# Eight buffers for gathered rows, lists numbered and gathered further ahead, and a first stage that waits per kind of transfer

## The chip, the cores and the metric

The kernel runs on one core of a Trainium2 chip. The metric is the device time of one execution in microseconds (us). The core has TensorE (PE), VectorE (DVE), ScalarE (ACT), GpSimd (POOL) and SyncE (SP), each with its own instruction queue; they meet only through semaphores. SP issues plain DMA transfers, GpSimd the indirect ones (gathers and scatters by a list of row numbers).

## The reference, cut to what matters

A transformer block over 512 tokens (8 sequences of 64) of width 512: attention over a long masked context, causal self attention, and a mixture of experts with 64 experts of which each token takes 8.

```python
# x: 512 tokens x 512; ctx: 8 x 1601 x 512, mask: 8 x 1601
x = x + xattn(layernorm(x), ctx, mask)       # scores, masked softmax, readout of ctx
x = x + attn(layernorm(x), w_qkv, w_out)     # 16 heads, causal
h = layernorm(x)
top_vals, top_idx = top_k(softmax(h @ router_w.T), 8)     # normalised to sum 1
out = 0
for e in range(64):                          # I = 128
    g, u = split(h @ gate_up[e].T)
    out += (silu(g) * u) @ down[e].T * weight_of(e)
x = x + out + sigmoid(h @ shared_expert_gate.T) * shared(h)
```

## The kernel before, in words

**First stage (lines 209 to 650).** The context attention goes over four tiles `j` of 128 tokens (two sequences each). Of each sequence's context only the chunks that the mask keeps take part, four at most in the straight path (`FEW` = 4); more are handled behind a branch (`further`), which isn't taken with these inputs. Chunks 0 and 1 are always needed (`SURE` = 2) and are loaded by SP (`load_sure`), chunks 2 and 3 by indirect DMAs of GpSimd (`load_kept`), once as columns for the scores (part 0) and once as rows for the readout (part 1). Each kind and part has its semaphore. `scores(j)` makes the scores of all four chunks after `wait_chunks(pe, j, 0)`, which waits for both kinds; `attend(j)` does the same for the readout with part 1. TensorE's order is scores(0), and then for each tile the branch, scores(j+1) and attend(j).

**Items (lines 1025 to 1722).** The experts are worked off as 65 items, one for each expert and one spare for an expert with more than 112 tokens. An item gathers the rows of its tokens (up to `SL` = 112) from `tokens` in DRAM to `gathered`, TensorE turns them (`turn`, line 1182), multiplies by the gate and up weights (`gate_up`, line 1203), and by the down weights (`down`, line 1210); the result `eo` is scattered to `rows` in DRAM (line 1172). In the step of item m TensorE does gate and up of m, down of m-1 and the turning of m+2. ScalarE prepares the down weights of m+1, makes the silu of m, copies the output of m-1 to one of four buffers `eo`, and copies the turned rows of m+2, in this order.

The row numbers of an item come in two ways. Items 0 to 33 and the spare one (item 54) are found by a comparison on VectorE (`pick_item`) and a small product on TensorE (`index_item`). Meanwhile VectorE makes sorted lists of all experts, a part in every second item, and reads them at item 28 (`LISTING`); from item 34 (`PICKED`) on the numbers are copied from the list. Both end in `number_item`, which writes `idx` and, in the step of item m, does item m+5.

GpSimd gathers item n+6 (`AHEAD`) and then scatters item n, in one queue. A gather waits for its numbers and for its buffer: `gathered` has four (`GB`), so gather n needs item n-4 turned. ScalarE's copy to `eo` waits for the scatter of four items before. SP loads the weights of item n into one of 16 places once item n-16 has been multiplied.

Of the kernel before, what the change touches and what calls it, by code (L numbers as in the profile page):

```python
# [14 lines left out]
P = 128  # L15
# [7 lines left out]
def build_program(nc, x, ctx_both, mask, consts, w_qkv, w_out, w_router, w_shared, w_expert, out, tokens, rows):  # L23
# [24 lines left out]
    GB, EB, DB = 4, 4, 4  # L48
# [3 lines left out]
    with ExitStack() as st:  # L52
# [34 lines left out]
        gathered = sb("gathered", [P, GB, D])  # L87
# [121 lines left out]
        with ExitStack() as ph:  # L209
# [103 lines left out]
            def wait_chunks(pe, j, part):  # L313
                pe.wait_ge(ld_sure[part][j % 2], 16 * SURE * HB * (j // 2 + 1))
                pe.wait_ge(ld_kept[part][j % 2], 16 * (FEW - SURE) * HB * (j // 2 + 1))
# [15 lines left out]
            with nc.Block() as block:  # L331
# [198 lines left out]
                def _(pe):  # L530
# [33 lines left out]
                    def scores(j):  # L564
# [3 lines left out]
                        wait_chunks(pe, j, 0)  # L568
                        for c in range(FEW):
                            for k in range(KD):  # L570
# [29 lines left out]
                    def attend(j):  # L600
# [25 lines left out]
                        wait_chunks(pe, j, 1)  # L626
# [9 lines left out]
                        for c in range(1, FEW):  # L636
                            for half in range(HB):
                                ins = sum_chunk(j, half, probT[:, j % 2, c], cbuf[j % 2][:, half, c, D:2 * D],
                                                False, c == FEW - 1)
# [385 lines left out]
        with ExitStack() as ph:  # L1025
# [17 lines left out]
            idx = sbp("idx", [SL, GROUP, 2], I32)  # L1043
            keys = sbp("keys", [E, 2, T])
# [22 lines left out]
            PICKED = LISTING + 6  # L1067
            ovb_ready, route_ready, w_step = semp("ovb_ready"), semp("route_ready"), semp("w_step")
# [4 lines left out]
            ld_g = [semp(f"ld_g{u}") for u in range(GB)]  # L1073
# [91 lines left out]

            def gather(b, u, slots):
                return nc.gpsimd.indirect_dma_start(  # L1167
                    gathered[0:slots, b], None, tokens, bass.IndirectOffsetOnAxis(ap=idx[0:slots, u, 0:1], axis=0),
# [11 lines left out]
            def turn(b, g):  # L1180
                for k in range(KD):
                    ins = nc.tensor.transpose(bank[:, b, k * SL:(k + 1) * SL], gathered[0:SL, g, k * P:(k + 1) * P],  # L1182
# [46 lines left out]
            OV_U, OV_G, OV_AT = GROUP - 1, GB - 1, 2 * NCOL  # L1229
# [26 lines left out]
            with nc.Block() as block:  # L1256
# [40 lines left out]
                def _(pool):  # L1297
# [9 lines left out]
                    def gather_item(n, u):  # L1307
                        pool.wait_ge(idx_ready, n + 1)
                        at_least(pool, sT_done, n - GB + 1)
                        move(gather, u % GB, u, ld_g[u % GB])  # L1310
# [6 lines left out]
                    TURNS = (PIPED - AHEAD) // GROUP  # L1317
                    HEAD = PIPED - AHEAD - TURNS * GROUP
                    for n in range(FRONT):
                        gather_item(n, n % GROUP)  # L1320
                    overflow_items(pool, ov_step)
                    for n in range(FRONT, AHEAD):
                        gather_item(n, n % GROUP)
                    for n in range(HEAD):
                        gather_item(n + AHEAD, (n + AHEAD) % GROUP)
                        scatter_item(n, n % GROUP)
# [464 lines left out]
```

## Time and profile before

| what | value |
|---|---|
| median of 3 runs | 400.48 us (400.29 to 401.45) |
| the profiled execution | 399.79 us |
| its span, first to last instruction | 398.1 us |
| mean granted TensorE clock | 0.986 |
| TensorE products busy | 353.0 us (89%) |
| VectorE, ScalarE, GpSimd busy | 226.4, 183.7, 176.2 us |
| chain that ended last | TensorE 33%, DMA 17% (gathers 12%) |

A row of the timeline begins with its start and its length in us, then engine, line, operation, tile written and tiles read, shapes, and how many instructions it merges; in brackets stands the engine's idle time ahead of it and what ended it. A row of a source line gives the count, the shortest, median and longest duration in ns, and the first and last start in us; "DMA to landing" is counted from the start of the issuing instruction. A row of a table by stretches gives the stretch, its length, busy time with count for PE, PEld, DVE, ACT and POOL, the granted TensorE clock (1.00 is full), the share of the DMA engines and GB/s. A small q behind an engine means its sequencer; "issue" means that no releaser was found. Numbers behind "L" are lines of the kernel before.

### The profile page before, as it was taken

Reading aid. Unit: us, or ns where it says so; the run is one execution under the profiler, and the core shown is the slowest. Engines: PE = TensorE matmul, PEld = TensorE weight load, DVE = VectorE, ACT = ScalarE, POOL = GpSimd, SP = SyncE. Lnnn points to the kernel's source line nnn. Section 1 sums busy time; section 2 is a strip of 40 time slices with the busy share of each in tenths; the row PEclk is TensorE's granted clock in tenths of the full one; section 3 lists DMA queues with packets and bytes.
Section 4 is the critical chain, followed back from the end, with each engine's and each line's share of the span. In section 5 each row is a group of like instructions: output and inputs, shape, how many; then the busy total and the mean of one; then the engine's idle time right before and its main releaser. Section 6 shows DMA issues by size and latency. Waiting matters only on the chain.

```text
span 398.1 us, 8574 instructions
## 1 busy us (share of the span) xinstructions
PE 353.0 (89%) x2884; PEld 267.6 (67%) x2885; DVE 226.4 (57%) x618; ACT 183.7 (46%) x364; POOL 176.2 (44%) x191
## 2 busy tenths in 40 slices
PE   2358896989998999899899999999999999999966
PEld 2356462334547565699799988887878779999522
DVE  3601332222558465688588988764445457764675
ACT  9313054121534317355356655555556556679200
POOL 0777750040000001356466766556757656775300
PEclk9999998999999999899899999999999999999999
DMA  7897656079961931169889999999989972326994
GB/s 234 272 328 245 200 184 244 20 216 423 417 199 24 410 126 39 56 207 322 276 300 336 334 340 314 324 320 332 341 294 326 314 285 82 86 79 185 342 399 180
DMA packets 34992, 99.05 MB, mean 249 GB/s; under 512 B 9449, under 2 KB 9577, under 8 KB 34810
## 3 DMA queue, kind: packets, MB, share of 16 engines
q1 hardware_dynamic: 21978, 77.47, 55.0%
q0 software_dynamic: 12960, 20.89, 16.2%
q8 instruction: 30, 0.49, 0.5%
q14 instruction: 24, 0.20, 0.1%
HBM read 97.61 MB, written 17.01 MB: 288 GB/s over the span
## 4 chain that ended last, share of the span: by engine, by line
PE 33%; DMA 17%; issue 5%; DVE 3%; POOL 2%; ACT 1%; POOLq 0%; DVEq 0%
PE bank L1203 19%; DMA gathered<-tokens,idx 12%; PE bank L1210 6%; PE bank L1182 4%; DMA rows<-eo,idx 3%; DMA places<-rows 2%; PE bank L1156 1%; DVE dn_lo L1513 1%; PE bank L1626 1%; POOL rows L1172 1%; POOL gathered L1167 1%; PE bank L1597 1%; DVE hid L1503 0%; ACT sil L1576 0%; DVE hid_hi L1506 0%
## 5 line engine op out<-in xcount | busy, mean ns | idle before, releaser
L1203 PE MATMUL bank<-slotT,places 128*128 128x112 f32 x1008 | 127.6, 281 | 0.0
L1167 POOL DMA_INDIRECT gathered<-tokens,idx x65 | 65.2, 1003 | 127.0 <-DVE idx L1163 100.4
L1203 PEld LDWEIGHTS bank<-slotT,places 128*128 128x128 f32 x1008 | 120.0, 195 | 0.0
L1172 POOL DMA_INDIRECT rows<-eo,idx x65 | 71.1, 1094 | 26.7 <-issue 17.9
L1503 DVE TENSOR_TENSOR hid<-sil,bank 128x112 f32<-128x112 f32 x65 | 17.6, 271 | 60.8 <-ACT sil L1576 58.7
L1581 ACT ACTIVATE eo<-bank 112x512 f32<-112x512 f32 x65 | 38.9, 598 | 28.0 <-PE bank L1210 28.0
L1182 PEld LDWEIGHTS bank<-ident,gathered 112*128 112x128 f32 x260 | 29.1, 142 | 23.4 <-DMA gathered<-tokens,idx 16.1
L1182 PE MATMUL bank<-ident,gathered 112*128 112x112 f32 x260 | 37.2, 266 | 7.3 <-DMA gathered<-tokens,idx 6.3
L1513 DVE TENSOR_TENSOR dn_lo<-places,dn_hi 128x512 fp32r<-128x512 f32 x63 | 43.1, 685 | 0.0
L1576 ACT ACTIVATE sil<-bank 128x112 f32<-128x112 f32 x65 | 17.2, 264 | 51.7 <-PE bank L1203 51.7
L1586 ACT ACTIVATE slotT<-bank 128x448 f32<-128x448 f32 x65 | 35.1, 540 | 11.1 <-PE bank L1182 10.7
L1571 ACT ACTIVATE dn_hi<-places 128x512 fp32r<-128x512 f32 x63 | 39.6, 628 | 0.0
L1210 PE MATMUL bank<-dn_hi,hid_hi 128*112 128x512 f32 x65 | 30.4, 467 | 0.5 <-DVE hid_lo L1508 0.5
L884 PE MATMUL bank<-xT,places 128*128 128x512 f32 x64 | 28.2, 594 | 0.0
L1210 PE MATMUL bank<-dn_hi,hid_lo 128*112 128x512 f32 x65 | 25.6, 394 | 0.0
L1210 PE MATMUL bank<-dn_lo,hid_hi 128*112 128x512 f32 x65 | 25.5, 393 | 0.0
L308 POOL DMA_INDIRECT cbuf<-in_ctx_both,ctx_row x16 | 17.3, 1080 | 14.4 <-DVE anyv L475 9.0
L1145 DVE TENSOR_TENSOR pick<-slot,posp 128x448 bf16<-128x448 bf16 x34 | 20.8, 614 | 0.9 <-DVE over_slot L1432 0.9
L884 PEld LDWEIGHTS bank<-xT,places 128*128 128x128 f32 x64 | 11.9, 190 | 13.9 <-issue 13.9
L1508 DVE TENSOR_TENSOR hid_lo<-hid,hid_hi 128x112 fp32r<-128x112 f32 x65 | 18.0, 276 | 2.2
L308 POOL DMA_INDIRECT places<-in_ctx_both,ctx_row x16 | 16.0, 1000 | 5.6 <-issue 4.6
L1626 PE MATMUL bank<-places,xT 128*128 128x512 f32 x32 | 14.7, 602 | 4.0 <-DMA places<-rows 4.0
(235 smaller groups left out, 487.8 us busy)
## 6 DMA issues: line engine op xcount, KB each, us to landing
places<-in_w_expert SPq DMA_DIRECT2D x63, 768.0 KB, 7.7
places<-rows SPq DMA_DIRECT2D x7, 1024.0 KB, 9.8
cbuf<-in_ctx_both SPq DMA_DIRECT2D x16, 256.0 KB
places<-in_ctx_both SPq DMA_DIRECT2D x16, 256.0 KB, 3.8
places<-in_w_qkv SPq DMA_DIRECT2D x1, 2048.0 KB, 8.3
last<-in_w_expert SPq DMA_DIRECT2D x2, 768.0 KB, 12.7
gathered<-tokens,idx POOLq DMA_INDIRECT x65, 6.7
rows<-eo,idx POOLq DMA_INDIRECT x65, 7.2
```

The source lines that it names most:

```text
L308: nc.gpsimd.indirect_dma_start(cbuf[j % 2][:, half, c, part * D:(part + 1) * D], None, ctx_rows, bass.IndirectOffsetOnAxis(ap=ctx_row[:, p ...
L884: ins = nc.tensor.matmul(bank[:, 4 + n % 2], wqkv_sb[:, k, g * P:(g + 1) * P], xT[:, k], start=(k == 0), stop=(k == KD - 1))
L1145: return nc.vector.tensor_tensor(pick[:, b], slot1[:].unsqueeze(1).broadcast_to([P, NT, SL]), posp[:, :, col].broadcast_to([P, NT, SL]), A ...
L1167: return nc.gpsimd.indirect_dma_start(gathered[0:slots, b], None, tokens, bass.IndirectOffsetOnAxis(ap=idx[0:slots, u, 0:1], axis=0), boun ...
L1172: return nc.gpsimd.indirect_dma_start(rows, bass.IndirectOffsetOnAxis(ap=idx[0:slots, u, 1:2], axis=0), eo[0:slots, b], None, bounds_check ...
L1182: ins = nc.tensor.transpose(bank[:, b, k * SL:(k + 1) * SL], gathered[0:SL, g, k * P:(k + 1) * P], ident[0:SL, 0:SL])
L1203: ins = nc.tensor.matmul(bank[:, 2 + b, half * SL:(half + 1) * SL], gate_w(w, half, k), slotT[:, b, k], start=(k == 0), stop=(k == KD - 1))
L1210: ins = nc.tensor.matmul(bank[0:SL, lead], h[:, b], w[:, d], start=(n == 0), stop=(n == 2))
L1513: nc.vector.tensor_tensor(dn_lo[:, u % DB], down_w(place(q, m + 1)), dn_hi[:, u % DB], ALU.subtract).then_inc(dn_ready, 1)
L1571: nc.scalar.activation(dn_hi[:, u % DB], down_w(place(q, m + 1)), ACT.Copy).then_inc(dn_hi_ready, 1)
L1581: nc.scalar.activation(eo[:, u % EB], bank[0:SL, 4 + u % 2], ACT.Copy).then_inc(eo_ready, 1)
L1586: nc.scalar.activation(slotT[:, u % 2], bank[:, u % 2, 0:KD * SL].rearrange("p (k s) -> p k s", k=KD), ACT.Copy).then_inc(sT_ready, 1)
```

## The change

Eight buffers hold gathered rows, four in `gathered` and four in `gathered_too`, which ScalarE clears at the start of the items (a tile that exists only there). Two buffers share a semaphore, so a gather now also waits until the gather of four items before has landed. From item 28 on, list items are numbered eight steps ahead and gathered nine items ahead, where it was five and six; up to there nothing moves. The spare item's picking, product and numbering move three steps up. The loop of GpSimd over groups of 16 is written out. In the first stage TensorE waits for SP's chunks before chunk 0 and for GpSimd's before chunk 2.

```diff
-    GB, EB, DB = 4, 4, 4
+    GB, EB, DB = 8, 4, 4
-        gathered = sb("gathered", [P, GB, D])
+        gathered = sb("gathered", [P, GB // 2, D])
-            def wait_chunks(pe, j, part):
-                pe.wait_ge(ld_sure[part][j % 2], 16 * SURE * HB * (j // 2 + 1))
-                pe.wait_ge(ld_kept[part][j % 2], 16 * (FEW - SURE) * HB * (j // 2 + 1))
+            def wait_chunks(pe, j, part, c):
+                if c == 0:
+                    pe.wait_ge(ld_sure[part][j % 2], 16 * SURE * HB * (j // 2 + 1))
+                if c == SURE:
+                    pe.wait_ge(ld_kept[part][j % 2], 16 * (FEW - SURE) * HB * (j // 2 + 1))
...
+            gathered_too = sbp("gathered_too", [P, GB // 2, D])
+            FURTHER = 3
-            ld_g = [semp(f"ld_g{u}") for u in range(GB)]
+            ld_g = [semp(f"ld_g{u}") for u in range(GB // 2)]
+            def rows_in(b):
+                return gathered[:, b] if b < GB // 2 else gathered_too[:, b - GB // 2]
...
                     def gather_item(n, u):
                         pool.wait_ge(idx_ready, n + 1)
                         at_least(pool, sT_done, n - GB + 1)
-                        move(gather, u % GB, u, ld_g[u % GB])
+                        at_least(pool, ld_g[u % (GB // 2)], n // (GB // 2) * 16)
+                        move(gather, u % GB, u, ld_g[u % (GB // 2)])
...
                     overflow_items(pool, ov_step)
+                    pool.wait_ge(turned_ready, 5)
                     for n in range(FRONT, AHEAD):
                         gather_item(n, n % GROUP)
-                    for n in range(HEAD):
-                        gather_item(n + AHEAD, (n + AHEAD) % GROUP)
-                        scatter_item(n, n % GROUP)
-                    with pool.Fori(0, TURNS) as q:
-                        for m in range(GROUP):
-                            gather_item(q * GROUP + (HEAD + m + AHEAD), (HEAD + m + AHEAD) % GROUP)
-                            scatter_item(q * GROUP + (HEAD + m), (HEAD + m) % GROUP)
-                    for n in range(PIPED - AHEAD, PIPED):
+                    gathered_to = AHEAD
+                    for n in range(PIPED):
+                        ahead = n + (AHEAD if n < LISTING else AHEAD + FURTHER)
+                        while gathered_to <= min(ahead, PIPED - 1):
+                            gather_item(gathered_to, gathered_to % GROUP)
+                            gathered_to += 1
                         scatter_item(n, n % GROUP)
...
-                        if exists(q, m + 5):
+                        if item(q, m) <= LISTING and exists(q, m + 5):
                             number_item(q, m + 5)
-                        if exists(q, m + 6) and by_pick(item(q, m + 6)):
+                        if item(q, m) > LISTING and exists(q, m + 5 + FURTHER):
+                            number_item(q, m + 5 + FURTHER)
+                        if item(q, m) + 6 + FURTHER == SPARE:
+                            pick_item(q, m + 6 + FURTHER)
+                        if exists(q, m + 6) and item(q, m + 6) < PICKED:
                             pick_item(q, m + 6)
...
                         if item(q, m) == LISTING:
                             read_lists()
+                            for n in range(PICKED, PICKED + FURTHER):
+                                number_item(q, n - q * GROUP)
...
                     nc.scalar.activation(ssil[:], bank[:, 2], ACT.Silu).then_inc(sh_sil, 1)
+                    nc.scalar.activation(gathered_too[:].rearrange("p b d -> p (b d)"),
+                                         ident[:, 0:1].broadcast_to([P, GB // 2 * D]), ACT.Copy, scale=0.0
+                                         ).then_inc(turned_ready, 1)
```

## Rows read from the trace of the kernel before

**Rows 1.** Timeline of TensorE's turnings, items 33 to 51, and two later ones.
```profile
269.95 0.60 PE L1182 MATMUL bank<-ident,gathered 112*128 112x112 f32 x4 [0.29 <-DMA gathered<-tokens,idx]
...
328.35 0.55 PE L1182 MATMUL bank<-ident,gathered 112*128 112x112 f32 x4
...
340.10 0.55 PE L1182 MATMUL bank<-ident,gathered 112*128 112x112 f32 x4
340.48 1.95 PE L1203 MATMUL bank<-slotT,places 128*128 128x112 f32 x16
...
342.96 0.55 PE L1182 MATMUL bank<-ident,gathered 112*128 112x112 f32 x4
```
**Rows 2.** Landing of the gathers of line 1167, from 262 to 300 us.
```profile
DMA to landing us min/median/max: 6.4/7.2/8.8
```
**Rows 3.** Timeline of TensorE, scores of tile 0 and start of tile 1.
```profile
22.02 1.98 PE L573 MATMUL bank<-cbuf,xT 128*64 128x128 f32 x16 [4.41 <-DMA cbuf<-in_ctx_both,ctx_row]
...
25.44 1.06 PE L573 MATMUL bank<-cbuf,xT 128*64 128x128 f32 x16
...
27.25 0.24 PE L578 MATMUL bank<-mneg,selw 104*64 104x128 bf16 x2
29.88 1.09 PE L573 MATMUL bank<-places,xT 128*64 128x128 f32 x16 [2.39 <-issue]
```
**Rows 4.** Sequencer rows of TensorE: the first wait and the branches.
```profile
L314 PEldq EVENT_SEMAPHORE  x1: 51/51/51, 19.4 to 19.4; - x1
...
L286 PEldq COMPARE_BRANCH  x12: 214/381/4097, 26.2 to 67.1; - x12
```
**Rows 5.** Timeline of the first stage, and landing of line 308's gathers.
```profile
28.30 1.00 POOL L308 DMA_INDIRECT cbuf<-in_ctx_both,ctx_row  x1 [1.16 <-PE bank L578]
...
50.19 1.09 PE L573 MATMUL bank<-places,xT 128*64 128x128 f32 x16 [0.50 <-DMA places<-in_ctx_both]
...
DMA to landing us min/median/max: 3.3/3.7/5.4
```
**Rows 6.** Timeline of ScalarE's clearing copies and of the items' start.
```profile
2.10 3.71 ACT L397 ACTIVATE cbuf<-rsum 128x2048 f32<-128x2048 f32 x2
...
162.15 0.55 ACT L1586 ACTIVATE slotT<-bank 128x448 f32<-128x448 f32 x1 [3.89 <-PE bank L1182]
...
164.25 1.11 POOL L1167 DMA_INDIRECT gathered<-tokens,idx  x1 [3.25 <-DVE idx L1163]
```
**Rows 7.** Timeline of GpSimd around item 28.
```profile
262.60 1.00 POOL L1167 DMA_INDIRECT gathered<-tokens,idx  x1 [1.29 <-DVE idx L1163]
263.90 0.99 POOL L1172 DMA_INDIRECT rows<-eo,idx  x1 [0.30 <-issue]
265.83 1.00 POOL L1167 DMA_INDIRECT gathered<-tokens,idx  x1 [0.94 <-DVE idx L1369]
267.96 0.97 POOL L1172 DMA_INDIRECT rows<-eo,idx  x1 [1.13 <-DVE idx L1369]
```
**Rows 8.** Timeline of TensorE at item 9's turning, and a stretch behind it.
```profile
191.54 0.60 PE L1182 MATMUL bank<-ident,gathered 112*128 112x112 f32 x4 [1.85 <-DMA gathered<-tokens,idx]
...
192.16 3.50 PE L1203 MATMUL bank<-slotT,places 128*128 128x112 f32 x16
...
192.00:194.00 2.00, 2.00 (x16) 2.00 (x15) 1.63 (x5) 1.06 (x2) 0.55 (x1) 0.61 0.99 347
```
**Rows 9.** Landing of the scatters of line 1172, from 262 to 300 us.
```profile
DMA to landing us min/median/max: 6.6/7.4/8.5
```
**Rows 10.** Timeline of ScalarE's output copies of items 28 and 32.
```profile
263.55 0.60 ACT L1581 ACTIVATE eo<-bank 112x512 f32<-112x512 f32 x1 [0.43 <-PE bank L1210]
...
276.19 0.60 ACT L1581 ACTIVATE eo<-bank 112x512 f32<-112x512 f32 x1 [0.42 <-PE bank L1210]
```
**Rows 11.** Busy time by stretches, late gathers and a load without gathers.
```profile
262.00:327.00 65.00, 60.45 (x463) 52.05 (x462) 30.55 (x105) 37.73 (x80) 41.52 (x40) 1.00 0.92 320
...
90.00:104.00 14.00, 14.00 (x105) 6.20 (x111) 3.67 (x3) 4.14 (x6) 0.00 (x0) 1.00 1.02 421
```

More of the change, by code:

```diff
@@ L567, in scores @@
                             pe.wait_ge(exp_ready, j - 1)
-                        wait_chunks(pe, j, 0)
                         for c in range(FEW):
+                            wait_chunks(pe, j, 0, c)
                             for k in range(KD):
@@ L625, in attend @@
                         pe.wait_ge(pT_copied, j + 1)
-                        wait_chunks(pe, j, 1)
+                        wait_chunks(pe, j, 1, 0)
                         for half in range(HB):
@@ L636, in attend @@
                         for c in range(1, FEW):
+                            wait_chunks(pe, j, 1, c)
                             for half in range(HB):
@@ L1164, in slot_numbers @@
                                                float(NONE), ALU.add, ALU.add).then_inc(done, 1)
+            def rows_in(b):
+                return gathered[:, b] if b < GB // 2 else gathered_too[:, b - GB // 2]
             def gather(b, u, slots):
                 return nc.gpsimd.indirect_dma_start(
-                    gathered[0:slots, b], None, tokens, bass.IndirectOffsetOnAxis(ap=idx[0:slots, u, 0:1], axis=0),
+                    rows_in(b)[0:slots], None, tokens, bass.IndirectOffsetOnAxis(ap=idx[0:slots, u, 0:1], axis=0),
                     bounds_check=T - 1, oob_is_err=False)
@@ L1181, in turn @@
                 for k in range(KD):
-                    ins = nc.tensor.transpose(bank[:, b, k * SL:(k + 1) * SL], gathered[0:SL, g, k * P:(k + 1) * P],
+                    ins = nc.tensor.transpose(bank[:, b, k * SL:(k + 1) * SL], rows_in(g)[0:SL, k * P:(k + 1) * P],
                                               ident[0:SL, 0:SL])
@@ L1228, in build_program @@
             FRONT = 3
-            OV_U, OV_G, OV_AT = GROUP - 1, GB - 1, 2 * NCOL
+            OV_U, OV_G, OV_AT = GROUP - 1, FRONT, 2 * NCOL
             SUM_BANK = (0, 1, 6, 7)
@@ L1316, in _ @@
                     AHEAD = 6
-                    TURNS = (PIPED - AHEAD) // GROUP
-                    HEAD = PIPED - AHEAD - TURNS * GROUP
                     for n in range(FRONT):
@@ L1692, in step @@
                             n, u = item(q, m + 2), (m + 2) % GROUP
-                            pe.wait_ge(ld_g[u % GB], fours(q, m + 2) * 16 + 16)
+                            pe.wait_ge(ld_g[u % (GB // 2)], fours(q, m + 2) * 16 + 16)
                             at_least(pe, sT_ready, n - 1)
@@ L1701, in step @@
                             nc.tensor.transpose(bank[0:SL, 6, 0:E], listed[:], ident[0:E, 0:E]).then_inc(route_done, 1)
-                        if exists(q, m + 5) and by_pick(item(q, m + 5)):
+                        if item(q, m) + 5 + FURTHER == SPARE:
+                            index_item(q, m + 5 + FURTHER)
+                        if exists(q, m + 5) and item(q, m + 5) < PICKED:
                             index_item(q, m + 5)
```

## The prediction

> **What bounds the kernel now.** I read the summary page first: TensorE is busy for 89% of the span, and the chain that ended last is mostly TensorE with one large foreign piece, the gathers. The change touches two stretches, so I then read the timeline of each. From 22 to 80 us (context attention) TensorE's queue runs almost without a hole, so what delays its first product delays everything behind it. From 164 to 369 us the 65 items run: gate and up product of item m, down product of m-1, turning of the gathered rows of m+2. Where nothing is late an item takes 2.87 us without the slot-picking product (340.10 to 342.96 [rows 1]). From the turning of item 33 at 269.95 to that of item 51 at 328.35 lie 18 items and 58.40 us, 3.24 each; 19 such turnings stand there and eleven name a gather as what they waited for, as the first does [rows 1]. 18 x 2.87 is 51.7, so **6.7 us** are lost to late gathers. They are late because a gather is issued about 7 us before TensorE wants it and lands 7.2 us (median, 8.8 at most) after its issue [rows 2].
>
> **First stage: waits per kind.** Before, the product of the first two context chunks (fetched by SP) also waited for the last two (fetched by GpSimd). It began at 22.02 after 4.41 us of idleness [rows 3]. TensorE's queue passed the combined wait for SP's chunks at 19.4 and took 51 ns for it, so they had landed; the register loads ahead of it end there, so 19.5 is the earliest start [rows 4]. The first two chunks took from 22.02 to 25.44, 3.42 us; the next two end at 27.49 (27.25 + 0.24), 2.05 later [rows 3]. Whether the first are slow because they follow a pause the rows don't tell; I keep 3.42. New: 19.5 + 3.42 = 22.92, by which time GpSimd's have landed (22.02), + 2.05 = 24.97 for the end: **2.5 us** earlier. Bounds: 3.4 if all run at the quick pace (the last pair then starts at 22.02), 0.8 if all run at the slow one (19.5 + 6.84 = 26.3) and a landing is late by half a us.
>
> Does all behind it move? Next is a branch, which the queue reaches at 26.2, before the products end, and TensorE starts again at 29.88 [rows 3, 4]. The branch takes no data, so it moves with the queue, but it falls into the time when the loads are thickest: I take off 0.3, at worst 1.0. SP's and GpSimd's next loads wait for the same products, so they move too (GpSimd by at most 0.9, its wait of 1.16 less the usual 0.3) [rows 5]. GpSimd issues one gather in 1.30 us and each lands in at most 5.4; its chunks of later tiles are now wanted 1.8 us or more after SP's, which covers the 1.6 us by which GpSimd then lags. Tile 3's first wait, 0.50 us on an SP load at 50.19, keeps its size, since that load hangs on the same products [rows 5]. For the later tiles the split wait brings nothing. **Stage 1: -2.5 + 0.3 = -2.2 us.**
>
> **Costs put at nothing.** The new clearing of the second half of the buffers is one ScalarE copy of 2048 columns; such a one takes 1.85 us (3.71 for two) and stands in ScalarE's idle 3.89 us ahead of 162.15 [rows 6]. Without that cover it would cost its 1.85. GpSimd's gather 3 now waits for it, but that gather is issued at 164.25 in any case [rows 6]. The unrolled GpSimd loop removes register work and its branch; 0.8 us of the idle 1.13 ahead of the store at 267.96 may be such a refill [rows 7], hidden behind items before and after. VectorE's numbering of three more items at item 28 is three small copies that no longer stand in later items; gather 33 goes ahead of them. Items 0 to 33 are issued as before: the losses there stay, such as the 1.85 us at 191.54 [rows 8].
>
> **Gathers nine ahead.** From item 34 on a gather is issued some 8.6 us earlier (3 x 2.87), so its lead becomes 15 us against 8.8 at most, and the 6.7 us go. What takes their place?
> *The junction.* At item 28 GpSimd issues gathers 34, 35, 36 and 37 in a row before it scatters item 28 (store 28). Each instruction with its pause is 1.30 us (262.60 to 263.90 [rows 7]). After gather 33 (262.60) and store 27 (263.90): 34 at 265.2, 35 at 266.5, 36 at 267.8. Gather 37 waits for the new condition, that gather 33 has landed, at 269.9 (its row is the turning at 269.95), plus 0.9 from release to start, as in the row at 265.83: 270.8. Store 28, queued behind it, starts at 272.1 instead of 267.96, and lands after 7.4 [rows 9] at 279.5. ScalarE needs that before it can copy item 32 into the same one of four output buffers. It would do so at 275.7 (276.19 in the old row [rows 10], less the waits gone by then), so it stands 3.8 us, and with it the copy of item 35's turned rows behind it: ready at 280.9 (0.60 and 0.55 for the two copies, rows of the kind in [rows 6, 10], and a pause) where TensorE wants it at 279.0. TensorE loses **2.0 us**. Bounds: 0 if the store lands in 5.4 or less, 3.1 if in 8.5. Store 29 starts at 274.7, 30 at 277.3, 31 at 279.9; their landings meet an already delayed ScalarE, and nothing is added.
> *The DMA engines.* At 3.24 us an item their share is 0.92 with 320 GB/s; the highest share sustained is 1.02 [rows 11]. So an item needs 0.92 x 3.24 / 1.02 = 2.92 us of them while weights are loaded, up to item 46 or so. 13 items x 0.05 is **0.7 us**. Less if TensorE lives on the weights already there (16 places): 0. More at a share of 1.00, 2.98 an item: 1.4.
> **Items: -6.7 + 2.0 + 0.7 = -4.0 us.**
>
> **Sum.** -2.2 - 4.0 = -6.2. The profiled execution took 399.79 us (span 398.1): 393.6. The runs' median is 0.7 above it, so I say **394.3**.
>
> **Rivals.**
> A. *The stall at the junction slows TensorE's clock too.* Ahead of 191.54 it idled 1.85 us, and from 192 to 194 its granted clock was 0.61: of its two levels, 1.2 and 2.4 GHz, mostly the lower. The gate and up product took 3.50 us, against 1.95 at 340.48 [rows 1, 8]. Against it: after 2.39 us of idleness at 29.88 sixteen products took 1.09, as quick as the 1.06 at 25.44 [rows 3]. Price 1.5: 395.8. 20%.
> B. *No stall and no DMA limit.* The store lands sooner, or ScalarE's slack takes it: 394.3 - 2.7 = 391.6. 15%.
> C. *Stores set the pace, and it may end slower.* Output buffers come back after: 3.0 us from the end of the copy to the store's start (264.15 to 267.96, less the extra 0.83), L to land, 0.6 for the next copy, once in four items [rows 7, 10]. With L = 7.4 that is 2.75 us an item, hidden. With L = 8.8 it is 3.1: 17 items x 0.23 = 3.9 in place of the 2.7 above: 395.5. If the fuller queue makes L 10.2 us the period is 3.45 and 17 x 0.58 = 9.9 us: 401.5. From about that point the kernel is slower; at L = 11 it is 404.9. For it: gathers and stores share one queue, and DMA share is 0.92 already. Against it: the number of transfers per us hardly grows, for GpSimd can't issue faster than one in 1.30. 7% that part of this lands at 396 to 399, 5% for slower.
> The Trainium skill, DMA: Bandwidth & Descriptors, section Queues, rings and completion order, says that each DMA engine goes round robin between the queues with work, a packet at a time. By that rule a store behind four gathers gets a turn only after theirs, each against one of the weight loads, which is how C would come about; no row here shows such a backlog.
> D. *Only one half works.* If the slow start or the branch eats the first gain: 396.5 (7%). If items go on at 3.24 because DMA, not issue time, limits them: 398.3 (8%); against it, the weights never made TensorE wait.
> E. *Nothing moves*, within 0.3% (1.2 us, what a measurement of this kernel tells from no change): 4%.
> My forecast has the rest, 34%, from 393.0 to 395.4.
>
> **Range and chances.** Faster by over 0.3%, below 399.3: forecast, A, B, D and most of C, 0.87; the same 0.07 (E and the tops of C and D); slower 0.06. Below 391.3 lies the outer half of B, above 397.8 the worst of C and D with E: 2 in 10 together, so 391.3 to 397.8.
>
> **What would show it.** The first context product starts near 19.5, and everything from 30 to 264 us lies 2 to 3 us earlier, the phase of items among it. Turnings of items 34 to 51 name no gather and stand 2.87 to 2.95 apart. In the items' stretch four GpSimd gathers follow one another, the fourth after a pause for a landing; then ScalarE's output copy of item 32 names a store's landing, and TensorE idles about 2 us once. I am wrong if the start at 19.5 brings no earlier 29.88, if output copies wait for stores again and again, or if gathers then take over 10 us to land.

## The result and the profile after

| | before | after |
|---|---|---|
| median of 20 runs each, taken in turn | 399.48 us | 395.77 us |
| profiled execution (its span) | 399.79 us (398.1) | 396.45 us (394.7) |

The ratio of the runs is 0.9927, 95% interval 0.9904 to 0.995: faster by 0.7%. A second series of 12 runs gave a median of 396.53 against 398.86 and a ratio of 0.9944 (0.9906 to 0.9982). The forecast was 394.3, with 391.3 to 397.8 as its range. Ratios leave disturbed runs out and medians don't, so the two need not agree to the last tenth.

In the changed kernel the names of the lines are: turning L1191 (before L1182), gate and up product L1212 (L1203), gather L1176 (L1167), scatter L1181 (L1172), output copy L1597 (L1581), copy of turned rows L1602 (L1586), context scores L576 (L573).

Two groups of the summary page (section 5) changed most: busy time, mean, then the engine's idle time just before and what ended it.

```profile
L1212 PE MATMUL bank<-slotT,places 128*128 128x112 f32 x1008 | 125.6, 278 | 4.5 <-ACT slotT L1602 4.5
...
L1597 ACT ACTIVATE eo<-bank 112x512 f32<-112x512 f32 x65 | 38.8, 597 | 47.4 <-DMA rows<-eo,idx 26.7
```

The copy of an output into its buffer now stands 26.7 us for the landing of a scatter. No row of before has such a wait. TensorE in turn stands 4.5 us for ScalarE. Lateness of gathers has not gone either: the chain that ended last (section 4) holds gathers for 6% and 4% and scatters for 5% of the span, against 12% and 3% before.

**First stage.** TensorE's timeline answers [rows 3]; behind it stand its sequencer's branches, which answer [rows 4].

```profile
19.34 1.98 PE L576 MATMUL bank<-cbuf,xT 128*64 128x128 f32 x16 [1.98 <-issue]
...
24.45 0.24 PE L581 MATMUL bank<-mneg,selw 104*64 104x128 bf16 x2
28.57 1.54 PE L576 MATMUL bank<-places,xT 128*64 128x128 f32 x16 [3.88 <-issue]
29.89 0.33 PE L581 MATMUL bank<-mneg,selw 104*64 104x128 bf16 x2
30.00 1.93 PE L576 MATMUL bank<-places,xT 128*64 128x128 f32 x16
...
34.11 0.66 PE L622 MATMUL bank<-ident,prob 128*128 128x128 f32 x4
```
```profile
L286 PEldq COMPARE_BRANCH  x12: 208/362/5069, 23.4 to 66.0; - x12
```

The first product starts at 19.34, not 22.02, and the scores of tile 0 end at 24.69. But the branch at 23.4 took 5.07 us, where the longest before took 4.10 and the one at this place 3.46 (the row below, before, 18 to 36 us), and the next products ran in 1.54 and 1.93 us where 1.04 is the quick size.

```profile
L286 PEldq COMPARE_BRANCH  x4: 219/2008/3465, 26.2 to 35.9; - x4
```

At 34.11 this execution leads by 0.09 us. Before the pause at 61 us, which both kernels have, it is 1.2 us ahead again, and it loses that to TensorE's clock. Windows of 2 us (busy time of each engine, then the granted clock, the DMA share and GB/s):

```profile
64.00:66.00 2.00, 1.81 (x6) 1.30 (x7) 0.55 (x2) 1.92 (x3) 0.00 (x0) 0.50 0.51 207
66.00:68.00 2.00, 2.00 (x4) 0.96 (x3) 0.55 (x4) 0.00 (x0) 0.00 (x0) 0.50 0.05 14
68.00:70.00 2.00, 2.00 (x3) 0.68 (x2) 0.00 (x0) 0.00 (x0) 0.00 (x0) 0.50 0.00 0
```

The clock is at its lower level for all six us. Before it was 0.53 and 0.61 in the last two windows. In this one execution the first stage therefore gives nothing: item 1 is turned at 162.65, before at 162.66. The other profiles below show that this is one execution's chance.

**Items.** The junction at item 28, on GpSimd's timeline, answers [rows 7].

```profile
264.23 1.00 POOL L1176 DMA_INDIRECT gathered<-tokens,idx  x1 [0.30 <-issue]
265.53 1.50 POOL L1176 DMA_INDIRECT gathered<-tokens,idx  x1 [0.30 <-PE bank L1191]
267.33 0.99 POOL L1176 DMA_INDIRECT gathered_too<-tokens,idx  x1 [0.30 <-DMA gathered<-tokens,idx]
268.62 1.17 POOL L1176 DMA_INDIRECT gathered_too<-tokens,idx  x1 [0.30 <-ACT eo L1597]
270.10 0.97 POOL L1181 DMA_INDIRECT rows<-eo,idx  x1 [0.30 <-issue]
```

Gathers 34 to 37 go out in a row and scatter 28 starts at 270.10. ScalarE's timeline has the copies of items 32 and 33, which answer [rows 10]:

```profile
278.20 0.60 ACT L1597 ACTIVATE eo<-bank 112x512 f32<-112x512 f32 x1 [4.21 <-DMA rows<-eo,idx]
...
281.90 0.60 ACT L1597 ACTIVATE eo<-bank 112x512 f32<-112x512 f32 x1 [2.00 <-DMA rows<-eo,idx]
```

The waits do not end there. Landing times of the scatters issued from 268 to 325 us, who waited for them (us, times), and the busy window of the same stretch:

```profile
  ACT eo L1597: 26.7, 16
...
DMA to landing us min/median/max: 8.2/10.3/11.3
```
```profile
268.00:325.00 57.00, 51.54 (x399) 46.13 (x398) 25.38 (x85) 29.05 (x67) 36.25 (x38) 1.00 0.92 312
```

Scatters land after 10.3 us in the median; [rows 9] had 7.4. The trace records only four of these 18 landings. The copies that waited begin 8.0 to 12.8 us after the start of the scatter of four items before, 10.4 in the median of 14, which bears it out. The chain that ended last goes through one of them (start, duration):

```profile
274.78 8.88 DMA gathered_too<-tokens,idx
...
283.82 12.71 DMA rows<-eo,idx
...
297.10 0.55 ACT slotT L1602
```

The DMA share and the rate, 0.92 and 312 GB/s, are those of before [rows 11].

The difference of the two profiled executions, cut at the turnings of items 1, 33, 51 and 64:

| us | to 1 | 1 to 33 | 33 to 51 | 51 to 64 | 64 to end | end |
|---|---|---|---|---|---|---|
| before | 162.66 | 107.29 | 58.40 | 37.55 | 32.16 | 398.06 |
| after | 162.65 | 105.05 | 59.76 | 37.59 | 29.67 | 394.71 |

The stretch that was to gain 4 us lost 1.4. From 1 to 33 the first items account for it: up to item 9 before ran at a granted clock of 0.58 to 0.85 from 163 to 169 us and took the 1.85 us of [rows 8], 3.6 us in all, and items 9 to 33 gave 1.4 back. The last part gained 2.5 us. There the final products wait for ranks of output rows that are read back; the median landing of such a read was 9.8 us before, and in the page after (section 6) it is:

```profile
places<-rows SPq DMA_DIRECT2D x7, 1024.0 KB, 6.5
```

### The profile page after: what moved, and what is told of

Same layout as the page of the kernel before. It is cut to its first block, busy times and chain, and to the rows that moved or that the text cites. A ratio compares the mean times of both kernels' runs of the same rounds, so it can differ in the third digit from the quotient of the medians.

```text
span 394.7 us, 8559 instructions
## 1 busy us (share of the span) xinstructions
PE 352.2 (89%) x2884; PEld 267.9 (68%) x2885; DVE 226.7 (57%) x618; ACT 182.7 (46%) x365; POOL 175.7 (45%) x191
## 4 chain that ended last, share of the span: by engine, by line
PE 37%; DMA 17%; issue 3%; DVE 2%; POOL 1%; ACT 1%; DVEq 0%; POOLq 0%; ACTq 0%
PE bank L1212 21%; PE bank L1219 7%; DMA gathered<-tokens,idx 6%; DMA rows<-eo,idx 5%; PE bank L1191 5%; DMA gathered_too<-tokens,idx 4%; DMA places<-rows 2%; PE bank L1162 1%; PE bank L1642 1%; PE bank L1613 1%; POOL rows L1181 0%; DVE dn_lo L1520 0%; DVE idx L1169 0%; POOL gathered L1176 0%; DVE keys L1390 0%
## 5 line engine op out<-in xcount | busy, mean ns | idle before, releaser
L1212 PE MATMUL bank<-slotT,places 128*128 128x112 f32 x1008 | 125.6, 278 | 4.5 <-ACT slotT L1602 4.5
L1212 PEld LDWEIGHTS bank<-slotT,places 128*128 128x128 f32 x1008 | 117.5, 192 | 6.0 <-ACT slotT L1602 5.9
L1181 POOL DMA_INDIRECT rows<-eo,idx x65 | 68.2, 1048 | 28.8 <-issue 17.7
L1176 POOL DMA_INDIRECT gathered<-tokens,idx x33 | 34.6, 1047 | 93.5 <-DVE idx L1169 84.4
L1597 ACT ACTIVATE eo<-bank 112x512 f32<-112x512 f32 x65 | 38.8, 597 | 47.4 <-DMA rows<-eo,idx 26.7
L1176 POOL DMA_INDIRECT gathered_too<-tokens,idx x32 | 33.2, 1036 | 31.2 <-DVE idx L1169 15.2
L1602 ACT ACTIVATE slotT<-bank 128x448 f32<-128x448 f32 x65 | 35.0, 539 | 5.9 <-PE bank L1191 5.6
L1191 PEld LDWEIGHTS bank<-ident,gathered 112*128 112x128 f32 x132 | 14.7, 140 | 11.7 <-DMA gathered<-tokens,idx 7.1
L1191 PE MATMUL bank<-ident,gathered 112*128 112x112 f32 x132 | 18.6, 263 | 4.0 <-DMA gathered<-tokens,idx 3.3
L1191 PEld LDWEIGHTS bank<-ident,gathered_too 112*128 112x128 f32 x128 | 14.9, 140 | 6.0 <-DMA gathered_too<-tokens,idx 1.8
```

The lines of the kernel that those rows point to most:

```text
L1176: return nc.gpsimd.indirect_dma_start(rows_in(b)[0:slots], None, tokens, bass.IndirectOffsetOnAxis(ap=idx[0:slots, u, 0:1], axis=0), bound ...
L1181: return nc.gpsimd.indirect_dma_start(rows, bass.IndirectOffsetOnAxis(ap=idx[0:slots, u, 1:2], axis=0), eo[0:slots, b], None, bounds_check ...
L1191: ins = nc.tensor.transpose(bank[:, b, k * SL:(k + 1) * SL], rows_in(g)[0:SL, k * P:(k + 1) * P], ident[0:SL, 0:SL])
L1212: ins = nc.tensor.matmul(bank[:, 2 + b, half * SL:(half + 1) * SL], gate_w(w, half, k), slotT[:, b, k], start=(k == 0), stop=(k == KD - 1))
L1597: nc.scalar.activation(eo[:, u % EB], bank[0:SL, 4 + u % 2], ACT.Copy).then_inc(eo_ready, 1)
L1602: nc.scalar.activation(slotT[:, u % 2], bank[:, u % 2, 0:KD * SL].rearrange("p (k s) -> p k s", k=KD), ACT.Copy).then_inc(sT_ready, 1)
```

## The experiments

Each was run beside the kernel before; the profiled numbers are of one execution each.

**1. One half of the change at a time.** e1 is the kernel before with the split waits. e2 is the changed kernel with the waits together again:
```diff
-                if c == SURE:
+                if c == 0:
                     pe.wait_ge(ld_kept[part][j % 2], ...
```


> The kernel before with the split waits of the first stage alone. Theory 1 (lost at the branch): the first context product starts near 19.3 and its stage's scores end near 24.7, but the branch takes over 4 us and what is left goes in work at the lower clock; the time lies within 0.2% of the kernel before (398.7 to 400.3 for 399.5). Rival: the profile of the changed kernel was an unlucky one and the split is worth the 2.2 us of the forecast, 0.55%.

> The changed kernel with the combined wait of the first stage, so gathers and buffers alone. Theory 1: all of the measured gain (0.7%, some 3 us) is here. Rival: it has none or less than 1 us, because the items from 33 to 51 took 59.8 us in the changed kernel against 58.4, and the gain seen is the first stage's and luck with the clock.

Measured: e1 398.6 us, ratio 1.0021 (0.9981 to 1.0061); e2 398.54, ratio 1.0021 (0.9985 to 1.0057); the kernel before in the same series 399.24. Neither half alone can be told from no change, so e2's first theory, that all of the gain is in the gathers, is out. e1's time is within 0.2% of before, as its first theory had it, but its execution kept a lead at item 1. The stretches say more. e1: item 1 at 160.57, items 33 to 51 in 58.70 us. e2: item 1 at 164.31, items 33 to 51 in 59.02, with the output copies waiting as in the whole change. So in these executions the deep gathers give nothing in the items by themselves, and the waits' split shows at item 1.

**2. Eight output buffers; and a junction without its burst.** e3 is the changed kernel with eight output buffers in place of four (it leaves out the further spare items and contexts of more than four chunks, which these inputs don't have). e5 lets the gathers' lead grow by one at items 28, 32 and 36.
```diff
-    GB, EB, DB = 8, 4, 4
+    GB, EB, DB = 8, 8, 4
```
```diff
-    ahead = n + (AHEAD if n < LISTING else AHEAD + FURTHER)
+    ahead = n + (AHEAD if n < LISTING else min(AHEAD + FURTHER, AHEAD + 1 + (n - LISTING) // 4))
```


> The changed kernel with eight output buffers in place of four (it leaves out further spare items and contexts of more than four chunks, which these inputs don't have). Theory 1 (stores set the pace): ScalarE's 26.7 us of waits for stores go, items 33 to 51 take 52 to 54 us instead of 59.8, and the time falls by 4 to 7 us against the changed kernel, to 389 to 392. Rival 2 (the DMA engines are full): the stores only queue longer, the items still take 57 to 60 us, weights or gathers become what is waited for, and the time stays within 1.5 us of the changed kernel.

> The changed kernel, but from item 28 on the lead grows by one gather at items 28, 32 and 36 instead of by three at once. Theory 1 (stores late because three extra gathers stand ahead of them in GpSimd's queue): the run of output copies that wait for a store goes or shrinks below 8 us, items 33 to 51 take about 55 us, and the time falls by 2 to 4 us. Rival 2 (stores land late because the DMA queue is deeper and full, whatever the order): waits and time are within 1.5 us of the changed kernel.

Measured: e3 395.29, ratio 0.9928 (0.9884 to 0.9971); e5 395.58, ratio 0.9962 (0.9926 to 0.9998). Both are level with the changed kernel. In e5 the output copies still wait 27.0 us (16 times) and items 33 to 51 take 59.40: the order at the junction is not the cause. In e3 no output copy waits, items 35 to 41 go at 2.88, and then the turnings wait for gathers once more. Items 33 to 51 took 57.06 us, against 59.24 on average in the four profiles with four output buffers and deep gathers (after, e2, e5, e9). e3, the busy window and the landings of scatters, 268 to 325 us, and turnings from its timeline:

```profile
268.00:325.00 57.00, 54.19 (x421) 47.71 (x420) 28.25 (x97) 33.40 (x73) 36.66 (x37) 1.00 0.89 314
```
```profile
DMA to landing us min/median/max: 4.8/11.3/13.3
```
```profile
303.82 0.60 PE L1196 MATMUL bank<-ident,gathered_too 112*128 112x112 f32 x4 [0.21 <-DMA gathered_too<-tokens,idx]
307.14 0.60 PE L1196 MATMUL bank<-ident,gathered_too 112*128 112x112 f32 x4 [0.24 <-DMA gathered_too<-tokens,idx]
310.41 0.60 PE L1196 MATMUL bank<-ident,gathered_too 112*128 112x112 f32 x4 [0.19 <-DMA gathered_too<-tokens,idx]
```

More buffers make the landings longer (11.3 us), and the pace between these rows is 3.3 us. Two things hold it there. One is the engines: the window above reaches past the last load, issued at 318 us, and up to 300 us the share is higher than in any other kernel here.

```profile
268.00:300.00 32.00, 30.66 (x242) 27.42 (x240) 15.07 (x50) 18.95 (x42) 21.48 (x22) 1.00 0.96 334
```

The other is the wait that the change itself brought in, for the gather of four items before: it lets no more than four gathers be under way, whatever the buffers. GpSimd's next gathers in e3:

```profile
304.72 0.99 POOL L1181 DMA_INDIRECT gathered<-tokens,idx  x1 [1.03 <-PE bank L1196]
308.04 0.99 POOL L1181 DMA_INDIRECT gathered<-tokens,idx  x1 [1.04 <-PE bank L1196]
```

Each starts 0.90 us after the turning above it (303.82, 307.14), and that turning had itself waited for the landing of the gather four items before. So do all eight gathers from item 45 to 52. The turning is not what they wait for: the buffer was free since the turning of eight items before. With 12.4 us from a gather's start to its turning (291.39 to 303.82) and 0.9 more, four under way make 3.3 us an item. A semaphore for each of the eight buffers was not tried, so this rival stays open for e3.

**3. Is it the DMA engines? Half the bytes.** e6 is the changed kernel, e7 the kernel before, both with half of each weight load of items 16 to 62 (they leave out the other half of these weights):
```diff
-    sp.dma_start(place(q, m), w_expert[e].rearrange("a p n -> p (a n)")
+    sp.dma_start(place(q, m)[:, WE // 2:], w_expert[e].rearrange("a p n -> p (a n)")[:, WE // 2:]
```


> The changed kernel, with the second half of each weight row alone loaded for items 16 to 62 (it leaves out half of these weights; the products run on what stood in the place). If the DMA engines set the pace of the items (they are busy 0.91 of the time at some 315 GB/s in both kernels' stretch of slow items, and deeper buffers for gathers or for outputs changed neither), the half load takes their work per item from about 3.24 x 0.91 = 2.95 us to about 2.95 - 0.5 x 2.2 = 1.9 us: landings of gathers and stores fall to 3 to 6 us, no copy of an output stands for a store, and items 33 to 51 go at 2.87 each, 51.7 us where the changed kernel took 59.8; items 1 to 33 gain too (105.0 to 92 to 98). The whole comes to 375 to 384 us. If instead the output buffers or the distance of the gathers set the pace, whatever else the engines carry, the landings stay at 7 us and more and items 33 to 51 take 57 to 60 us; the whole stays over 390.

> The kernel before with the same half loads (it leaves out half of the weights of items 16 to 62). If the DMA engines set the pace, its gathers, too, land in 3 to 6 us, under the time that four buffers leave them, and items 33 to 51 take 51.7 to 53 us, so that the two kernels differ only by the first stage (2 us) and by nothing in the items. If the four gather buffers cost the old kernel time by themselves, it takes 55 to 58 us here where the changed one takes 52, and the difference of the two kernels grows from 3.7 us to 6 or 9 us.

Measured: e6 384.03, ratio 0.9617 (0.958 to 0.9653); e7 385.67, ratio 0.9695 (0.9653 to 0.9737). Items 33 to 51 took 51.97 and 51.60 us: TensorE's own pace in both. e6, window and landing of scatters; then e7, window and landing of gathers:

```profile
268.00:325.00 57.00, 57.00 (x462) 53.02 (x461) 34.28 (x112) 36.09 (x80) 44.80 (x41) 1.00 0.63 193
```
```profile
DMA to landing us min/median/max: 3.0/4.4/5.0
```
```profile
268.00:325.00 57.00, 57.00 (x463) 53.14 (x462) 34.01 (x111) 36.02 (x79) 44.80 (x40) 1.00 0.65 197
```
```profile
DMA to landing us min/median/max: 3.0/5.1/5.7
```

With four gather buffers and with eight, the items run at one pace: once the engines have room, a gather lands in 5.1 us and four buffers do. The lateness that both kernels suffer comes from long landings, and these from the engines' load. The first theory stands; the rival, that buffers or lead set the pace whatever the engines carry, falls. What the test can't tell is whether the full engines or a ring of four with long landings held the items, since half the bytes relieve both. Items 1 to 33 also took 100.0 us in place of 105 to 107, where 92 to 98 had been expected of e6, and its time is at the upper end of its 375 to 384.

**4. Spreading the loads.** Loads keep 16 places filled, so up to item 48 one full load goes with each item, and behind it the engines are half idle (share 0.36 from 325 to 350 us after). e10 (changed kernel) and e12 (kernel before) let the distance shrink, load by load, from 16 to about 8 items:
```diff
-    sp.wait_ge(eo_done, item(q, m) - GROUP + 1)
+    sp.wait_ge(eo_done, q * (GROUP + 3) + m + m * 3 // GROUP - GROUP - 2)
```


> The changed kernel, with the loads of expert weights spread over more items: load n waits for the output of item n-16 in the changed kernel, here for one that is later by 0 at load 16, 3 at 32, 6 at 48 and 9 at 63, so that 47 loads lie over 57 items and not over 48. Nothing is left out. If the DMA engines set the pace, the load of the engines per item falls by one part in six of the weights' 2.2 us, about 0.35 us, and items 16 to 48 come down from 3.25 towards 2.9 us, while items 49 to 57, which ran at 2.87 with few loads, have more beside them and stay at 2.87 to 3.0: a gain of 5 to 10 us, 386 to 391 in all. If output buffers or gather distance set the pace and not the engines' load, nothing moves: 394 to 397. If the loads come too late (a load lands in 7.7 us, and the last one is issued 5 items, 14 us, ahead of its use), the products wait for places at the end and it is slower, 397 to 405.

> The kernel before with the same spread of the loads, nothing left out. If the engines' load sets the pace, it gains as the changed kernel does, 389 to 395, less where its gathers, two items later than the changed kernel's, still come after 6 us; the difference between the two spread kernels then shows what eight gather buffers are worth once the engines have room: by the forecast's own terms up to 6 us, against next to none without the spread. If the engines' load doesn't set the pace, it stays at 398 to 400.

Measured: e10 390.26, ratio 0.9776 (0.9734 to 0.9817); e12 396.94, ratio 0.9883 (0.9823 to 0.9944), 2 us over its first theory's 389 to 395 and still under the rival's 398 to 400. The three kernels of the next series complete the square, with e9, the changed kernel again:

> The changed kernel once more, beside the kernels with spread loads on one chip: 395.8 by both theories, and 5 to 6 us over the spread version (390.3) if the spread's gain is real.

> Loads spread, eight gather buffers with their order, but the two waits of the first stage together again as in the kernel before. Nothing is left out. If the first stage's split is worth what the start of the items shows (mean start of item 1 at 161.3 in six profiles with it, at 164.3 in four without: 3.0 us), this stands 3.0 us over the spread version, at 393, and 3 to 4 us under the kernel before with spread loads (396.9), which is then what the gather buffers give once the engines have room. If the split gives back what it gained in the later stages, as the sum of the two single parts without the spread would have it (398.2 alone), it comes to 390.5 to 391.5.

> Loads spread on the kernel before with the first stage's waits split, four gather buffers. Nothing is left out. If deep gathers pay once the engines have room, items 33 to 64 take 96.5 us here as in the unsplit one (56.9 + 39.7) against 93.5 with eight buffers, and the whole comes to 393 to 394.5. If the spread alone does all and the gather buffers are worth nothing, it comes to 390.3, level with the version that has all three.

| loads spread | four gather buffers | eight |
|---|---|---|
| waits together | 396.94 (e12) | 392.55 (e13), ratio 0.9846 (0.9809 to 0.9883) |
| waits split | 395.3 (e14), ratio 0.9855 (0.9786 to 0.9924) | 390.26 (e10) |

Without the spread: 396.53 (e9) against 398.86 for before. With it, by the medians, the gathers nine ahead are worth 4.4 and 5.0 us, the split waits 1.6 and 2.3. These are medians of six runs, e10 and e12 on one chip and e13 and e14 on another, and e12's runs spread from 390.90 to 398.73. The means of the six differ by 3.3 and 4.7 for the gathers, 1.5 and 3.0 for the waits. The ratios, on which one low run of e12 and of e14 weighs heavily, give 1.5 and 3.2 for the gathers and 1.1 and 2.8 for the waits. So the gathers' gain is well supported and its size is not: 3 to 5 us by medians and means. The profiles agree: items 33 to 64 took 96.6 and 98.6 us with four gather buffers, 92.0 and 93.5 with eight, against 96.0 (before) and 97.4 (after) without the spread. The gain that was forecast exists, and it comes when the engines get room: with four gather buffers and the loads spread they stood at 0.84 (e12) and 0.82 (e14) from 268 to 325 us, and turnings still waited for gathers. e14's expectation missed by 1 to 2 us: 98.6 where 96.5 was written. Its loads last until item 57, and turnings waited for gathers for 3.5 us after 320 us; e12 has the same loads and waited 1.2, so the difference between the two is not explained. e13 landed on its first theory (393).

**5. All together.** e15 adds the eight output buffers to e10 (leaving out what e3 leaves out).

> Loads spread, eight gather buffers and eight output buffers (it leaves out the further spare items and contexts of over four chunks, which these inputs do not have). In the spread version ScalarE's copies of outputs still stood 22.4 us for stores, and two steps of items 33 to 51 took 4.2 to 4.3 us and six 3.1 to 3.4 instead of 2.87, 4.5 us in all over 18 x 2.87. If only the output buffers hold these, they go: items 33 to 51 take 52 to 53 us and the whole 386 to 387. If the engines are still the limit there (busy 0.88), the wait moves from stores back to gathers as in the unspread kernel with eight outputs, and the whole stays at 389 to 391.

Measured: 387.91, ratio 0.9726 (0.9679 to 0.9773), the fastest that computes the whole for these inputs. Items 33 to 51 took 53.03 us, as its first theory had it; the whole is 1 us over that theory's 386 to 387, and this execution reached item 1 only at 165.43. Its window and landings of scatters:

```profile
268.00:325.00 57.00, 56.59 (x452) 52.12 (x451) 31.89 (x106) 35.02 (x78) 41.94 (x39) 1.00 0.90 308
```
```profile
DMA to landing us min/median/max: 6.6/9.3/12.0
```

The engines are nearly as busy as before (0.90), the landings long (9.3), and TensorE is busy for 56.59 of 57 us: eight buffers on each side hide a landing of 9 us if the work per item fits. Four gathers under way are enough here, since (9.3 + 0.9) / 4 = 2.6 us is less than the 2.87 of an item.

## Why the prediction was right, and where it failed

The time was in the range and the sign right, but that the number came out is in good part luck: the items, which were to give 4.0 us, gave nothing, and 1.8 us came from the end of the kernel, which the prediction doesn't have. Of its own three signs of being wrong two came true, output copies that wait again and again and gathers that take over 10 us to land (median 9.1, at most 12.2, from 268 to 325 us).

- **Stage 1, -2.5 + 0.3 = -2.2.** The start (19.34 for 19.5) and the end of tile 0's scores (24.69 for 24.97) are as worked out; the lower bound of 0.8 is 0.65 by its own numbers (27.49 - 26.34 - 0.5). What follows is uneven: the profile after shows nothing left at item 1. Over all fourteen profiles the query and key products begin at 84.84 us on average in the nine kernels with split waits (83.17 to 88.35) and at 87.22 in the five without (85.58 to 88.11): **2.4 us**, the term as forecast, where the standard error of the difference is 0.7. The branch term of 0.3, at worst 1.0, was mis-sized: the first branch took 4.40 us on average in the nine and 3.54 in the five, 0.9 more, and 5.07 against 3.46, 1.6, in the two executions compared here. Tile 1's first product starts 1.8 us earlier on average (28.13 against 29.92). Much of the spread is the clock. The pause of 3.04 us near 61 us stands in all fourteen; behind it the granted clock fell in nine (to 0.50 to 0.54 in some window of 2 us) and stayed at 1.00 in five (e1, e2, e6, e10, e14). Of the nine kernels with split waits, the four at the full clock begin the query and key products at 83.76 us on average, the other five at 85.71.
- **Costs put at nothing.** Nothing in the profiles speaks against them. Items 1 to 33 take the same without and with the deep gathers: 105.29 in e1, 104.92 in e2, 105.05 after; the 107.29 of before is its execution's slow start.
- **The junction, +2.0.** The step came as written: four gathers, scatter 28 at 270.10 (forecast 272.1, sooner, since gather 33 had landed before 267.7), the copy of item 32 standing 4.21 us (3.8), one turning 4.77 us after the last, 1.9 over 2.87. But e5 smooths the burst and gains nothing, so this stall is only the first of many and no cost of its own. What the term should have been is the four output buffers' cost over the whole stretch: 59.24 us with them against 57.06 with eight, 2.2 us, near the 2.0 by chance.
- **The DMA engines, +0.7: the step that failed.** I divided by the highest share sustained, 1.02 with 421 GB/s, a row of loads by SP alone [rows 11]. In the items' mix of loads, gathers and scatters no long stretch held that: 0.92 in before and after and 0.89 in e3 over 268 to 325 us, with 312 to 320 GB/s, and 0.96 with 334 GB/s in e3 up to 300 us, while loads lasted. The work of an item was sized rightly: 0.96 x 3.09 (e3, items 33 to 44) = 2.97 us, as 0.92 x 3.24 = 2.98. At 0.96 it takes 3.1 us and not 2.92, so over the 15 items up to item 48, while loads last, the engines alone cost about 3.5 us over TensorE's 2.87, by this estimate. With eight buffers on both sides e3 stood 57.06 - 51.7 = 5.4 us over TensorE's pace, which is the engines and the wait for the gather of four items before, on which the prediction counted once, for gather 37. So where the prediction had 0.7 the runs have 5.4, most of the 6.7 that the gathers' lead was to bring; the output buffers took the rest and a little more. The half loads give the parts, from the windows of 268 to 300 us: 0.73 x 2.87 = 2.10 us of engine work per item with half loads (e6), so a full load is about 1.7 us of it and a gather with its scatter about 1.2. e6's window:

```profile
268.00:300.00 32.00, 32.00 (x260) 29.72 (x259) 17.34 (x57) 20.48 (x46) 25.25 (x23) 1.00 0.73 222
```

- **Rival C, and D's second half.** C had 7% and 5%: output copies that wait again and again, which is what the profile shows, 16 times. Its rule held and its price did not. At a landing of 10.2 us it gave 3.45 us an item; the median was 10.3, and from the turning of item 33 (267.69) to that of item 44 (305.99) an item took 3.48. But it charged 17 items at that pace, 9.9 us over TensorE's, and behind item 44 they took 3.07: the stretch stood 59.76 - 51.7 = 8.1 us over it, 1.4 over before. And its sum, 401.5, lacks the 1.8 us of the end. In e3 the rule has nothing to act on, and the gathers' ring of four takes its place: a landing as long as the free buffers allow, at nearly the same pace. D had 8% for "items go on at 3.24", for 398.3. My argument against it, that the weights never made TensorE wait, was a bad one: the loads run 16 items ahead, so what full DMA engines delay is the gather and the scatter, which have no such reserve. The round robin of which C speaks (the Trainium skill, DMA: Bandwidth & Descriptors, section Queues, rings and completion order) fits landings that grow with the load, 4.4 us at a share of 0.63 and 10.3 at 0.92; no run here separates it from a plain queue.
- **What stood in for it.** The end, from the turning of item 64, took 29.67, 30.05, 29.07 and 29.39 us in after, e2, e5 and e9, against 32.16 and 30.50 in before and e1: 1.8 us that the prediction has nowhere. With nine ahead the gathers are out by item 55, and the last scatters and the ranks read back have the engines to themselves; that this is the reason was argued and not tried. Against it, e3 has the same lead and took 32.01 us, and its reads of ranks landed after 9.8 us as before; with half loads the end took 30.42 with the lead (e6) and 30.06 without (e7); with the loads spread the difference is 1.1 us. The cause of these 1.8 us stays open. So the sum reads -2.4 for the first stage, about +0.7 for items 33 to 51 (59.24 on average in those four against 58.55), -1.8 for the end: -3.5, where -6.2 was forecast, and 2.3 and 3.7 were measured.
- **Rival A.** In the profile after no product behind the junction ran at the lower clock: 2.04 us for the sixteen after TensorE's 1.66 us of waiting. In e9, the same kernel once more, it came about as written. TensorE waited 2.55 us, its granted clock fell to 0.50, and the sixteen took 3.75 us:

```profile
280.72 3.75 PE L1212 MATMUL bank<-slotT,places 128*128 128x112 f32 x16 [2.55 <-ACT slotT L1602]
...
284.00:286.00 2.00, 2.00 (x9) 1.55 (x8) 0.63 (x3) 1.27 (x4) 1.70 (x2) 0.50 0.54 194
```

The turning of item 37 stands 7.93 us behind that of item 36 there, 4.77 in after. Yet items 33 to 51 took 58.79 us, 1.0 less than in after. While TensorE was slow the DMA engines had less to do (share 0.54 in this window), and the output copies waited 20.9 us for scatters in all, against 26.7. So this rival's stall was seen and its price of 1.5 us was not.

Open: why each half alone gave 0.6 us and both together 2.3 to 3.7. The medians of the changed kernel and of before move by 0.6 to 0.8 us from series to series, so the gap is at the edge of what these series tell. Open too: buffers and lead were never changed apart. In before each gather of items 34 to 55 starts 5.1 to 5.9 us after the turning that frees its buffer, so there it was not the buffer that held it.

## What to carry to other kernels

When a wait on a transfer is removed by more buffers, look at what share the DMA engines have in that very mix of transfers. If it is already near the most that this mix reaches and the waits are for landings that grew beyond those of a quiet stretch, deeper buffers mostly hand the wait to the next ring; take bytes away from the stretch, or move them to where the engines are idle, and then the buffers pay. A transfer with a long reserve (weights 16 items ahead) never showed as what was waited for here, and it was still the one to move. And count what caps the transfers under way, not the buffers alone: two buffers that share a semaphore can let only one be under way.

## What the runs showed of the hardware

- DMA engines near their full share moved fewer bytes in the mix: 421 GB/s at 1.02 for plain loads [rows 11], 334 GB/s at 0.96 for loads of 6 KB a partition with indirect transfers of 2 KB a row between them (e3, 268 to 300 us). Over 268 to 325 us that mix stood at 0.89 to 0.92 and 312 to 320 GB/s in six kernels (before, e1, after, e2, e5, e3).
- A scatter of 112 rows landed in a median of 4.4 us with the engines at 0.63 (e6), and in 10.3 to 11.3 us at 0.92 and 0.89 with more of them outstanding (after, e3), at the same rate of bytes as before, where it took 7.4.
- The first branch of TensorE's queue (line 286) took from 2.53 us (e13) to 5.07 (after) in fourteen executions, with the DMA share at 0.91 in before and 1.03 in after from 20 to 30 us.
- After one and the same pause of TensorE, 3.04 us near 61 us, the granted clock fell to 0.50 to 0.54 in nine of fourteen executions and stayed at 1.00 in five. A single profile moves by about 2 us through it.
- After a wait of 2.55 us in e9 the granted clock fell to 0.50, and after one of 1.66 us at the same place in after it stayed at 1.00.
